# Moving the issue of a zero fill from SyncE to ScalarE, and two smaller moves, in an attention and mixture-of-experts kernel

## The edit

The loop that issues the 80 zero stores moves from SyncE, where it stood behind the stores of the normalized tiles, to ScalarE, where it stands behind the first two square roots and a wait for the last quarter of the input. The weights of the first 8 experts are issued by SyncE behind the first two tiles staged for scattering, with a semaphore of their own, in place of GpSimd between its scatters; the loop over the other experts is renumbered. In the second attention the two additions of a pair of heads stand apart: one behind the masking of the pair, one at its end.

```diff
         @block.sync
-            clear = slot_rows.rearrange("(n p r) d -> n p (r d)", p=P, r=ZROWS)
-            sp.wait_ge(zeros_ready, 1)
-            with sp.Fori(0, SLOTS // (P * ZROWS)) as n:
-                sp.dma_start(clear[n], zeros).then_inc(cleared, 16)
-
             sp.wait_ge(tiles_ready, 1)
...
             for j in range(2):
                 stage_scatter(j, 0, True)
+            for e in range(RING):
+                sp.dma_start(ring_gu[:, e, :, 0:F], rows(A["L0_ffn_We_gate"][e])).then_inc(first_weights, 16)
+                sp.dma_start(ring_gu[:, e, :, F:2 * F], rows(A["L0_ffn_We_up"][e])).then_inc(first_weights, 16)
+                sp.dma_start(ring_d[:, e, :], A["L0_ffn_We_down"][e]).then_inc(first_weights, 16)
             with sp.Fori(1, NB // 2) as g:
...
         @block.gpsimd
-            def load_expert(j, e, first):
-                if not first:
-                    end = pool.value_load(ends_row[0:1, bass.ds(e - RING, 1)], min_val=1, max_val=PAIRS + 1)
-                    pool.wait_ge(pairs_done, end)
+            def load_expert(j, e):
+                end = pool.value_load(ends_row[0:1, bass.ds(e - RING, 1)], min_val=1, max_val=PAIRS + 1)
+                pool.wait_ge(pairs_done, end)
+                pool.sem_inc(blocks_begun, 1)
...
             for j in range(ROWS):
                 scatter(j, 0, first=j < 3)
-                for e in range(j * RING // ROWS, (j + 1) * RING // ROWS):
-                    load_expert(e % 2, e, True)
...
+            pool.wait_ge(first_weights, 48 * RING)
+            pool.sem_inc(experts_ready, RING)
             for j in range(2):
-                pool.wait_ge(weights_in[j], 48 * (RING // 2))
-            pool.sem_inc(experts_ready, RING - 2)
-            with pool.Fori(RING // 2, E // 2) as g:
+                load_expert(j, RING + j)
+            with pool.Fori(1, (E - RING) // 2) as g:
                 for j in range(2):
                     announce(j, g - 1)
-                    load_expert(j, 2 * g + j, False)
+                    load_expert(j, RING + 2 * g + j)
             for j in range(2):
-                announce(j, E // 2 - 1)
+                announce(j, (E - RING) // 2 - 1)
...
         @block.scalar
             keep_std(0)
             keep_std(1)
+            clear = slot_rows.rearrange("(n p r) d -> n p (r d)", p=P, r=ZROWS)
+            act.wait_ge(zeros_ready, 1)
+            act.wait_ge(x_in[NX - 1], 16)
+            with act.Fori(0, SLOTS // (P * ZROWS)) as n:
+                act.dma_start(clear[n], zeros).then_inc(cleared, 16)
             for n in range(2, NX):
                 for m in range((n - 2) * PER // 2, (n - 1) * PER // 2):
                     keep_xT(m)
...
         @block.vector
                     if live:
                         mask_pair(i, s, nth)
+                    if combining:
+                        add_row(i, 2 * s)
...
                     if combining:
-                        n = s // 4
-                        combine(2 * (i - HALF - 1) + n, 2 * ((i + 1) % 2) + n, range(s % 4 * 2, s % 4 * 2 + 2))
+                        add_row(i, 2 * s + 1)
+
+            def add_row(i, n):
+                combine(2 * (i - HALF - 1) + n // K, 2 * ((i + 1) % 2) + n // K, (n % K,))
```

More of the change, by code:

```diff
@@ L289, in build @@
         scattered = [sem(f"scattered{j}") for j in range(2)]
+        first_weights = sem("first_weights")
         weights_in = [sem(f"weights_in{j}") for j in range(2)]
```

## The program it belongs to

```python
# x: (4, 1024, 256), float32; T = 4096 tokens, D = 256
xn = layernorm(x)
# attention: 16 heads of 16, a window of 128 keys, plus a remote part over
# 64 pooled latents, mixed by a gate per head
attn = (gate * local + (1 - gate) * remote) @ out_w + out_b
# experts: 64 of width 128, 8 for each token
scores = sigmoid(xn @ gate_w.T)
tidx = top_8(scores + gate_bias, within the best 4 of 8 groups)
tw = 2.5 * scores[tidx] / sum(scores[tidx])
y = sum over the 8 of tw * ((silu(xn @ Wg[e]) * (xn @ Wu[e])) @ Wd[e])
shared = (silu(xn @ Ws_gate) * (xn @ Ws_up)) @ Ws_down
return x + attn + y + shared
```

## The kernel as it stood

| | before |
|---|---|
| median of 3 runs | 1621.5 us |
| profiled execution, its span | 1619.07 us, 1617.5 us |
| PE, DVE, ACT, POOL busy | 83%, 58%, 56%, 44% |
| stretch 80 to 120 us | PE 6.65 us, DVE 35.61 us, ACT 2.31 us, POOL 0.00 us busy of 40; DMA share 1.02, 405 GB/s |
| stretch 200 to 240 us | PE 21.41 us, DVE 10.65 us busy of 40; DMA share 0.34, granted clock 0.76 |
| stretch 1200 to 1618 us | PE 346.68 us, DVE 317.03 us busy of 418; granted clock 0.90 |
| the additions (L1498), 256 | 483 ns each, 123.7 us busy, 21.2 us idle before them, 12.6 us of it until the addition ahead of them was done |

### Its profile

The page is one execution under the profiler, slowest core; times in us unless marked ns, Lnnn a source line. Parts: engine busy times, 40 slices in busy tenths (PEclk is TensorE's granted clock), DMA queues, the critical chain, the costliest instruction groups (busy, mean ns, idle before and its releaser), DMA issues.

```text
span 1617.5 us, 38863 instructions
## 1 busy us (share of the span) xinstructions
PE 1342.6 (83%) x9257; PEld 1237.3 (76%) x9259; DVE 930.1 (58%) x3565; ACT 905.5 (56%) x2362; POOL 710.2 (44%) x865
## 2 busy tenths in 40 slices
PE   5217758888897888999999999999788988888885
PEld 4216748788787887989898898889777878878784
DVE  7886424545455553444444444433567778777786
ACT  2104435555565666666666666666545655655563
POOL 6501875666566631222222223100565656555661
PEclk9658779999899999999999999999879889998988
DMA  7998432222222214767776767654232222222231
GB/s 228 371 405 316 140 111 87 86 90 84 88 88 91 88 55 136 213 216 223 217 216 214 217 207 221 201 161 151 86 88 86 81 81 84 78 87 81 84 87 34
DMA packets 154987, 237.63 MB, mean 147 GB/s; under 512 B 21825, under 2 KB 121922, under 8 KB 154946
## 3 DMA queue, kind: packets, MB, share of 16 engines
q1 hardware_dynamic: 121154, 144.82, 27.1%
q0 software_dynamic: 33792, 92.32, 17.9%
HBM read 111.24 MB, written 125.83 MB: 147 GB/s over the span
## 4 chain that ended last, share of the span: by engine, by line
PE 69%; DVE 10%; another core or an unknown queue 8%; issue 7%; ACT 5%; DMA 1%; DVEq 0%; SPq 0%; ACTq 0%
PE psS L874 19%; PE psS L737 10%; PE psT L858 5%; PE psO L883 4%; PE psT L751 4%; PE psM L883 4%; PE psV L724 2%; PE psV L695 2%; PE psT L765 2%; PE psQ L684 2%; PE psQ L705 1%; PE psM L793 1%; DVE sm L1453 1%; PE psO L763 1%
## 5 line engine op out<-in xcount | busy, mean ns | idle before, releaser
L605 POOL DMA_INDIRECT shared_mem<-slot_outs,idx_st x256 | 262.5, 1025 | 177.7 <-issue 65.1
L874 PEld LDWEIGHTS psS<-sm,wt 128*128 128x128 f32 x2560 | 297.8, 191 | 40.9 <-ACT sm L1123 37.6
L874 PE MATMUL psS<-sm,wt 128*128 128x128 f32 x2560 | 323.9, 280 | 3.8 <-ACT sm L1123 1.9
L552 POOL DMA_INDIRECT slot_rows<-x_out_st,idx_st x256 | 257.3, 1005 | 153.2 <-issue 62.7
L737 PE MATMUL psS<-kT,qz 128*128 128x192 f32 x1024 | 247.6, 369 | 27.4 <-DVE qz L1385 26.4
L1037 ACT COPY prT<-psT 128x384 f32<-128x384 f32 x256 | 122.2, 478 | 245.6 <-PE psT L751 116.1
L1138 ACT COPY wt<-shared_mem 128x512 f32 x320 | 197.8, 619 | 103.5 <-issue 102.6
L1029 ACT ACTIVATE pr<-sm,nmax 128x192 f32<-128x192 f32 x512 | 204.9, 448 | 85.9 <-DVE nmax L1453 80.8
L737 PEld LDWEIGHTS psS<-kT,qz 128*128 128x128 f32 x1024 | 182.8, 210 | 33.2 <-DVE qz L1385 26.9
L520 POOL DMA_DIRECT2D shared_mem<-in_L_ffn_We_gate x64 | 45.4, 710 | 334.2 <-PE psO L883 191.3
L1453 DVE CUSTOM_DVE_ANT_0 sm<-psS,pr 128x192 f32<-128x192 f32 x512 | 162.0, 354 | 39.6 <-issue 37.7
(11 more groups left out here) (255 smaller groups left out, 2605.2 us busy)
## 6 DMA issues: line engine op xcount, KB each, us to landing
slot_rows<-wt SPq DMA_DIRECT2D x80, 512.0 KB, 5.2
pr<-slot_rows SPq DMA_DIRECT2D x160, 256.0 KB, 3.1
slot_outs<-sm SPq DMA_DIRECT2D x160, 256.0 KB, 2.5
shared_mem<-in_L_ffn_We_gate POOLq DMA_DIRECT2D x64, 128.0 KB, 3.3
shared_mem<-in_L_ffn_We_up POOLq DMA_DIRECT2D x64, 128.0 KB, 3.8
shared_mem<-in_L_ffn_We_down POOLq DMA_DIRECT2D x64, 128.0 KB, 3.5
x_all<-in_L_attn_x SPq DMA_DIRECT2D x4, 1024.0 KB, 9.6
xn_tiles<-sm SPq DMA_DIRECT2D x32, 128.0 KB, 1.9
```

The costliest lines, as they stand in the source:

```text
L552: pool.indirect_dma_start(slot_rows, bass.IndirectOffsetOnAxis(ap=idx_st[:, j, k:k + 1], axis=0), x_out_st[:, j % 2, :], None).then_inc(sc ...
L605: pool.indirect_dma_start(rows_in[:, j, k, :], None, slot_outs, bass.IndirectOffsetOnAxis(ap=idx_st[:, j, k:k + 1], axis=0)).then_inc(rows ...
L874: last = mm(psS[:, j % 2, (2 * a + n) * P:(2 * a + n + 1) * P], wt[j % 2][:, a, c, n * F:(n + 1) * F], xsT[:, j % 2, a, c, :], start=(c == ...
```

## Timing with the edit

Slower: a run takes 4.2% more time than it did.

The kernel became slower: 1695.45 us median (1681.52 to 1697.97, 10 runs) against 1625.58 us (1616.94 to 1628.91, 10 runs), a ratio of 1.0418 with a 95% interval of 1.0383 to 1.0452. That is 69.9 us more; the two profiled spans, 1617.5 and 1695.5 us, are 78.0 us apart.

What follows compares the result with a forecast made beforehand. The prediction took a serial chain of ScalarE's copies, VectorE's routing and the start of attention to bound the kernel where the change acts first: 1621.5 + 100 - 8 - 5 = about 1708 us, range 1675 to 1728.

Steps and rivals of the forecast that it cites:

- the step that carried the sum: Front of the kernel: 80 zero stores hold ScalarE before its first copy, delaying routing and attention some 100 us.
- The size of the slip: Start of attention: ScalarE held from about 20 until about 122 us, first score product at about 232 instead of 132 us.
- What comes back in attention: First attention: no scattering wait for the zero fill, quieter memory, 24 weight issues off GpSimd; together 8 us saved.
- a quieter memory: First blocks of the first attention: less memory traffic there, counted within the 8 us saved.
- The additions: Second attention: setting them apart saves VectorE at most 12.6 us of waits on itself; 5 us given.
- The way to the other side: ScalarE's queue takes stores at tens of nanoseconds each, fill ends early, about 1600 us; faster by over 0.5% given 0.07.

## Review

### Why the prediction was right

**The main cause, and the step that carried the sum.** The kernel became 69.9 us slower because ScalarE, which now issues the 80 zero stores, was held by them for 97 us ahead of the copies that everything behind them needs. The prediction said that ScalarE would be held by the 80 issues as SyncE had been, about 1.25 us each, ahead of the copies on which the routing and then everything else depend. That is what happened: the 78 issues behind its square roots kept ScalarE's queue from 18.97 to 116.25 us, its first copy of a transposed tile slipped from 21.5 to 116.4 us, and attention's first score product from 132.1 to 222.8 us. With only the fill moved the kernel took 1684.68 us against 1614.89 us, a ratio of 1.0425, where the whole change had 1.0418. With the fill equally early but issued by SyncE, the first score product came at 152.4 us: about 20 us of such a slip can come from the fill's traffic, and the other 70 us need an engine on the path to be the issuer. The Trainium skill says, in DMA: Bandwidth & Descriptors, section Issuing engines are not separate DMA queues, that starting DMAs on several engines saves only the sequencer's time for the start, which is "usually small relative to the DMA itself". For one store the trace agrees (0.91 us in the median to issue it, 13.0 us until it landed). For the loop it was not small: the 78 issues held ScalarE 97 us, 1.25 us each, and the same fill issued by SyncE at about the same time held that one 104 us.

**The size of the slip.** It was put at 100 us, and was 90.7. The hold was put at 20 to 122 us; the issues ran from 17.4 to 116.25 us, so they began 2.6 us earlier and took 98.8 instead of 102 us. Another 4 us were gained in the routing, for a reason that the prediction didn't see (below): the copies slipped by 94.9 us and the score product by 90.7 us.

**What comes back in attention.** The prediction gave 8 us for three things together: the start of the scattering (GpSimd's indirect stores into `slot_rows`, paced by attention's pairs of heads), a quieter memory and the weights. The first attention became 20.1 us shorter (482.9 to 462.8 us); this term was sized too small by 12 us. It had looked only at whether the end of the scattering starts the experts. The loss was in the middle: with the scattering starting 23 us behind attention, because it had to wait for the fill, one tile's block of attention took 51.2 us from its projection to the next tile's, where most take 28. After the change the scattering starts 1.3 us behind the first score product and that block takes 28 us. Moving the fill alone to ScalarE gave 19.0 us in attention with GpSimd still loading the weights. Moving the weights alone to SyncE gave 9.1 us in attention and 11 us in all, but only 1 us more on top of the fill; the long block was then an earlier one, where GpSimd issued 24 scatters without a pause. Making each paced scatter wait for five more pairs of heads, with the fill left where it was, brought the long block to 39.9 us and the time to 0.9970 (0.9946 to 0.9994). A part of the stall is thus the run of scatters that finds its waits already met. The fill's own traffic, the prediction's quieter memory, is not seen to be the rest: while it still moved, attention's way from the first score product to the second tile's projection took 12.5 us, and 12.9 us after the change without it. What the rest is, and how scatters hold up the other engines, stays open.

**The additions.** The prediction gave 5 us for setting them apart. Alone they gave 1618.06 us against 1614.89 us, a ratio of 1.0017 (0.9995 to 1.0040): no gain. The waits that they were to remove did go (idle time in front of them 21.2 to 1.1 us), but they were not on the path: VectorE then waited 36.9 instead of 17.2 us for TensorE's scores. The stretch from the second attention on was 7.5 us longer in the profile after (489.8 us). It lay between 476.4 and 484.7 us in the five profiled kernels with the additions unmoved, and was 486.5 us with them alone set apart. Both kernels with the additions apart are above all five others, so a loss of a few us is possible, but the timed runs don't show one clear of their interval.

**The sum.** 100 - 8 - 5 = 87 us were forecast on top of 1621.5 us, the median of three runs; 69.9 us came between the medians of ten, and ten gave 1625.58 us before. In the profiles a slip of 90.7 us, 20.1 us back in attention and 7.5 us more behind it make 78.0 us; the other 8 us are the spread of single runs: the profiled run before lay 6.5 us under its median and the one after 1.7 us above. So the slip was put 9 us too high and the return in attention 12 us too low, which both made the forecast too long, and the additions' 5 us, which did not come, worked the other way. That part of these errors cancelled is luck; the mechanism and its size within 10% are not.

**The way to the other side.** That ScalarE's queue would take the stores in tens of nanoseconds each did not hold: an issue took 338 ns at least and 912 ns in the median, and a store landed 13.0 us after its issue.

### What to carry to other kernels

In three places the engine that issued these 80 stores of 512 KB was held for about as long as they took to move (41.9 MB, 104 us at the 405 GB/s of the stretch from 80 to 120 us): 100 us (SyncE, before), 97 us (ScalarE) and 104 us (SyncE, early). So such a loop belongs in the program of an engine that nothing on the path is waiting for, or behind its urgent work. Read the queue's own rows (length of the issues beside the time to landing), not the busy shares: issues count as no busy time here, and ScalarE's share even fell from 56% to 53%. And when a producer starts late with its pacing already satisfied, look for the stretch in which it catches up: the cost may be there and not at its end.

### What the runs showed of the hardware

VectorE's additions with two operands in SBUF slowed down while GpSimd ran its own additions. In the kernel before, GpSimd added the output bias from 35.4 to 64.1 us, and VectorE's group sums in that time, in order of time (start, length):

```profile
56.47 1.09 DVE L1253 TENSOR_TENSOR shared_mem<-shared_mem 128x512 f32<-128x512 f32 x1
...
63.58 0.83 DVE L1257 TENSOR_TENSOR sm<-sm 128x256 f32<-128x256 f32 x1
64.44 0.42 DVE L1262 TENSOR_TENSOR small<-sm 128x256 f32<-128x256 f32 x1
```

The same instructions after the change, when GpSimd had finished at 141.4 us:

```profile
150.10 0.69 DVE L1257 TENSOR_TENSOR shared_mem<-shared_mem 128x512 f32<-128x512 f32 x1
...
154.39 0.42 DVE L1261 TENSOR_TENSOR sm<-sm 128x256 f32<-128x256 f32 x1
```

1.09 against 0.69 us and 0.83 against 0.42 us; the step from 0.83 to 0.42 us in the kernel before comes with GpSimd's last addition, while the zero fill moved on until 152 us, so the fill is not its cause. From its first group sum to the step behind the last VectorE took 11.65 us before (53.25 to 64.90 us) and 7.72 us after (147.58 to 155.30 us); this is the 4 us by which the routing became shorter. The Trainium skill names this contention in GPSIMD Engine Reference, section 1. Specifications: GpSimd's interfaces to SBUF are shared with VectorE, with contention for instructions of VectorE that have two inputs in SBUF. The trace agrees (0.83 against 0.42 us).
